# Four shared PSUM banks given out by estimated release instead of in turn, and the MLP's first projections moved by a slot

## The diff under test

Each use of the four shared banks now carries two lengths written into the file: how long TensorE works on it and how long its reading takes after that. With these the Python function runs a clock of its own and gives each piece the bank (or the two neighbours) that this clock says is free first. The order of the work on TensorE does not depend on it. Beside that, the plain MLPs (layers 0, 1 and 3) start one slot earlier, and the norm's transposition of every MLP falls into the slot of the first projection. Where that slot is wide, or lies behind the last slot, the first projection is done whole, as before. Where it is narrow, it is cut in two halves in two slots, each half is copied out of PSUM with its bias at once, and a single gelu over all four blocks follows in SBUF. Four of the sixteen MLP items are cut so: two each of layers 0 and 3. The gated MLP of layer 2 keeps its slot.

```diff
@@ slots of the MLP @@
-def up_slot(i):
-    return attention_out_slot(i - PAIRS) + 3
+def up_slot(i, half=0):
+    at = attention_out_slot(i - PAIRS) + (3 if GLU[layer_of(i)] else 2)
+    return at + half if in_halves(i) else at
+
+
+def in_halves(i):
+    at = attention_out_slot(i - PAIRS) + 2
+    return not GLU[layer_of(i)] and at in QUAD and is_narrow(QUAD[at][0])
+
+
+def down_slot(i):
+    return up_slot(i, 1) + 1

 def norm_slot(i):
-    return up_slot(i) - 1 if is_mlp(i) else FIRST[i] - lead(i) - 1
+    return up_slot(i) if is_mlp(i) else FIRST[i] - lead(i) - 1

 def out_slot(i):
-    return up_slot(i) + 1 if is_mlp(i) else attention_out_slot(i)
+    return down_slot(i) if is_mlp(i) else attention_out_slot(i)
...
@@ the banks @@
+LENGTH = {"mod": 1.2, "heads": 1.0, "heads8": 0.55, "turned": 0.3, "back8": 0.25, "ctx": 0.3, "ctx_norm": 0.3, "ctx_proj": 0.45,
+          "norm": 0.25, "qk": 0.87, "qk8": 0.87, "back": 0.45, "o8": 0.25, "v": 0.43, "v8": 0.45, "out": 1.8, "up": 0.9}
+TAKEN = {"mod": 1.5, "heads": 1.0, "heads8": 0.8, "turned": 1.2, "back8": 0.8, "ctx": 0.6, "ctx_norm": 0.8, "ctx_proj": 0.8,
+         "norm": 1.0, "qk": 1.6, "qk8": 1.3, "back": 0.9, "o8": 1.5, "v": 0.9, "v8": 1.5, "out": 1.5, "up": 2.5}
+WIDE_SCORES, NARROW_SCORES, NARROW_SLOT = 1.0, 0.6, 3.3

 def ring_places():
-    at, there, places = 0, [None] * RING, {}
+    there, free, places, now = [None] * RING, [0.0] * RING, {}, 0.0

     def place(key, banks=1):
-        nonlocal at
-        if at + banks > RING:
-            at = 0
-        places[key] = (at, [there[b] for b in range(at, at + banks)])
-        for b in range(at, at + banks):
-            there[b] = key
-        at = (at + banks) % RING
+        nonlocal now
+
+        at = min((range(r, r + banks) for r in range(RING + 1 - banks)), key=lambda some: max(free[r] for r in some))
+        places[key] = (at, [there[r] for r in at])
+        now = max([now] + [free[r] for r in at]) + LENGTH[key[0]]
+        for r in at:
+            there[r], free[r] = key, now + TAKEN[key[0]]

     place(("mod", 0))
     for n in range(START, END):
+        began = now
...
+        if n in QUAD:
+            now += WIDE_SCORES if n in WIDE_NO else NARROW_SCORES
...
-        for i in up_at(n):
-            for u in range(F // up_group(i)):
-                place(("up", i, u))
+        for i, half in ups_at(n):
+            for u in range(F // 2 if i in GLU_MLP else 1):
+                place(("up", i, half, u))
+        if n in NARROW_NO:
+            now = max(now, began + NARROW_SLOT)
     return places
...
@@ ScalarE @@
+            def take_up(i, half):
+
+                e, c, layer = MLP_ITEM[i], HALVES_MLP[i], layer_of(i)
+                act.wait_ge(up_projected, F * e + F // 2 * (half + 1))
+                if half == 0 and e >= 2:
+
+                    act.wait_ge(out_projected, OUT_NO[MLP_ITEMS[e - 2]] + 1)
+                for u in range(F // 2):
+                    f = F // 2 * half + u
+                    at = layer * 2 * F + f
+                    nc.scalar.activation(hidden[e % 2][:, f, :], ring(("up", i, half, 0))[:, u * W:(u + 1) * W], ACT.Identity,
+                                         bias=small_part("h_b")[:, at:at + 1]).then_inc(up_copied, 1)
+                if half == 1:
+                    act.wait_ge(up_copied, F * c + F)
+                    nc.scalar.activation(hidden[e % 2][:], hidden[e % 2][:], GELU[layer]).then_inc(hidden_ready, F)
...
-                for i in up_at(n):
-                    gelu(i)
+                for i, half in ups_at(n):
+                    if in_halves(i):
+                        take_up(i, half)
+                    else:
+                        gelu(i, half)
...
@@ TensorE @@
-            def mlp_up(i):
+            def mlp_up(i, half):
                 s, p = divmod(i, PAIRS)
                 layer = layer_of(i)
-                pe.wait_ge(weights_loaded[s], 16)
-                pe.wait_ge(hT_ready, NORMT_NO[i] + 1)
-                g = up_group(i)
-                for f in range(F):
-                    if f % g == 0:
-                        dst = await_place(("up", i, f // g))
+                if half == 0:
+                    pe.wait_ge(weights_loaded[s], 16)
+                    pe.wait_ge(hT_ready, NORMT_NO[i] + 1)
+                for u in range(F // 2):
+                    f = F // 2 * half + u
+
+                    if GLU[layer] or u == 0:
+                        dst = await_place(("up", i, half, u))
...
```

More of the change, by code:

```diff
@@ L88 @@
 GLU_MLP = numbered(i for i in MLP_ITEMS if GLU[layer_of(i)])
-START, END = -3, SLOTS + 7
+START, END = -3, SLOTS + 8
 def lead(i):
@@ L98, in attention_out_slot @@
     return FIRST[i] + (QUADS + 1 if is_wide(i) else QUADS + 2)
-def up_slot(i):
-    return attention_out_slot(i - PAIRS) + 3
+def up_slot(i, half=0):
[6 more added lines that the diff above has]
+    return up_slot(i, 1) + 1
 def norm_slot(i):
-    return up_slot(i) - 1 if is_mlp(i) else FIRST[i] - lead(i) - 1
+    return up_slot(i) if is_mlp(i) else FIRST[i] - lead(i) - 1
 def out_slot(i):
-    return up_slot(i) + 1 if is_mlp(i) else attention_out_slot(i)
-def up_group(i):
-    return 1 if GLU[layer_of(i)] else 2
+    return down_slot(i) if is_mlp(i) else attention_out_slot(i)
 def norms_at(n):
@@ L139, in back8_at, with ups_at, downs_at @@
     return [i for i in NARROW_ITEMS if out_slot(i) == n]
[L142 to L147, removed]
+def ups_at(n):
+    return [(i, half) for i in MLP_ITEMS for half in range(2) if up_slot(i, half) == n]
+def downs_at(n):
+    return [i for i in MLP_ITEMS if down_slot(i) == n]
 def outs_at(n):
     return [i for i in ATT_ITEMS if out_slot(i) == n]
-OUT_ORDER = [i for n in range(START, END) for i in outs_at(n) + down_at(n)]
+HALVES_MLP = numbered(i for i in MLP_ITEMS if in_halves(i))
+OUT_ORDER = [i for n in range(START, END) for i in outs_at(n) + downs_at(n)]
 OUT_NO = numbered(OUT_ORDER)
@@ L218, in ring_places @@
             place(("v8", i))
-        for i in outs_at(n) + down_at(n):
+        for i in outs_at(n) + downs_at(n):
             place(("out", i))
-        for i in up_at(n):
-            for u in range(F // up_group(i)):
-                place(("up", i, u))
+        for i, half in ups_at(n):
[3 more added lines that the diff above has]
+            now = max(now, began + NARROW_SLOT)
     return places
@@ L345, in ring, with ring_pair @@
         def ring(key):
-            return ps[:, RING_AT + PLACE[key][0], :]
+            return ps[:, RING_AT + PLACE[key][0][0], :]
+        def ring_pair(key):
+            at = RING_AT + PLACE[key][0][0]
+            return ps[:, at:at + 2, :]
         small_loaded = sem("small_loaded")
@@ L412, in build @@
         up_projected = sem("up_projected")
+        up_copied = sem("up_copied")
         gate_ready = sem("gate_ready")
@@ L438, in taken @@
                 if i in GLU_MLP:
-                    return glu_ready, F * GLU_MLP[i] + key[2] + 1
-                return hidden_ready, F * PLAIN_MLP[i] + up_group(i) * (key[2] + 1)
+                    return glu_ready, F * GLU_MLP[i] + F // 2 * key[2] + key[3] + 1
+                if in_halves(i):
+                    return up_copied, F * HALVES_MLP[i] + F // 2 * (key[2] + 1)
+                return hidden_ready, F * PLAIN_MLP[i] + F // 2 * (key[2] + 1)
             if kind == "ctx":
@@ L653, in take_back, with gelu @@
                                ).then_inc(oT_ready, 1)
-            def gelu(i):
+            def gelu(i, half):
                 e, layer = MLP_ITEM[i], layer_of(i)
-                for f in range(F):
-                    act.wait_ge(up_projected, F * e + (f // up_group(i) + 1) * up_group(i))
+                for u in range(F // 2):
+                    f = F // 2 * half + u
+                    act.wait_ge(up_projected, F * e + (f + 1 if GLU[layer] else F // 2 * (half + 1)))
                     if f == 0 and e >= 2:
@@ L664, in gelu @@
                     bias = small_part("h_b")[:, at:at + 1]
-                    g = up_group(i)
                     if GLU[layer]:
-                        nc.scalar.activation(gate[e % 2][:, f, :], ring(("up", i, f))[:, W:2 * W], GELU[layer],
+                        nc.scalar.activation(gate[e % 2][:, f, :], ring(("up", i, half, u))[:, W:2 * W], GELU[layer],
                                              bias=bias).then_inc(gate_ready, 1)
                     else:
-                        nc.scalar.activation(hidden[e % 2][:, f, :], ring(("up", i, f // g))[:, f % g * W:(f % g + 1) * W], GELU[layer],
+                        nc.scalar.activation(hidden[e % 2][:, f, :], ring(("up", i, half, 0))[:, u * W:(u + 1) * W],
+                                             GELU[layer],
                                              bias=bias).then_inc(hidden_ready, 1)
+            def take_up(i, half):
[11 more added lines that the diff above has]
+                    nc.scalar.activation(hidden[e % 2][:], hidden[e % 2][:], GELU[layer]).then_inc(hidden_ready, F)
```

(42 more changed lines are left out.)

## The program it belongs to

```python
# layer 0 (16 heads of 8); layer 3 has the same form, with a projected context and the tanh form of gelu
h = _ln(x, ln1_w, ln1_b) * (1 + sc1[:, None, :]) + sh1[:, None, :]
q, k, v = jnp.split(h @ Wqkv + bqkv, 3, axis=-1)
x = x + _attn(q, k, v) @ Wos + bos
h = _ln(x, ln2_w, ln2_b) * (1 + sc2[:, None, :]) + sh2[:, None, :]
x = x + _attn(h @ Wq + bq, context @ Wk + bk, context @ Wv + bv) @ Woc + boc
h = _ln(x, ln3_w, ln3_b) * (1 + sc3[:, None, :]) + sh3[:, None, :]
x = x + jax.nn.gelu(h @ W1 + b1, approximate=False) @ W2 + b2
# layer 1 (16 heads of 64): the same form, with rotary q and k in both attentions
q, k = _rope(q, sin, cos), _rope(k, sin, cos)
# layer 2 (16 heads of 64): no rotation, and a gated MLP
a, gate = jnp.split(x @ W1 + b1, 2, axis=-1)
return a * jax.nn.gelu(gate, approximate=False) @ W2 + b2
```

## The kernel as it stood

| | before |
|---|---|
| median of three runs | 799.8 us (798.21 to 802.27) |
| the profiled execution | 798.32 us, its span 796.5 us |
| TensorE (PE) busy | 722.5 us, 91% of the span |
| VectorE (DVE) busy | 505.5 us, 63% |
| ScalarE (ACT) busy | 420.5 us, 53% |
| GpSimd (POOL) busy | 342.4 us, 43% |
| TensorE's granted clock, mean over the span | 0.998 of full speed |
| share of the chain that ended last | PE 76%, DVE 10%, ACT 5%, issue 4%, POOL 3% |

### Its profile

How to read it: one execution, slowest core, us unless ns; L and a number is a source line. 1 busy time by engine, 2 the same in 40 slices (tenths; PEclk the granted TensorE clock), 3 DMA queues, 4 the chain that set the end, 5 groups by cost and what they waited for, 6 DMA issues and landing times.

```text
span 796.5 us, 23985 instructions
## 1 busy us (share of the span) xinstructions
PE 722.5 (91%) x10024; PEld 590.4 (74%) x10024; DVE 505.5 (63%) x884; ACT 420.5 (53%) x828; POOL 342.4 (43%) x565
## 2 busy tenths in 40 slices
PE   5998988899989899899999999999999989888875
PEld 4776666687778778787878888888888877666664
DVE  4699887675765765656535445546445568889761
ACT  2455666556444444546465454445456457455663
POOL 5245335988877877856502201101102314523311
PEclk9999999999999999999999999999999999999999
DMA  8320000000000020000002000000000000000000
GB/s 323 150 105 5 3 2 2 2 2 2 2 1 3 2 107 2 2 2 2 3 9 99 2 2 2 2 2 2 2 2 1 2 2 2 2 2 2 9 8 14
DMA packets 5673, 17.70 MB, mean 22 GB/s; under 512 B 1472, under 2 KB 3776, under 8 KB 4800
## 3 DMA queue, kind: packets, MB, share of 16 engines
q1 hardware_dynamic: 5568, 16.18, 5.5%
HBM read 15.65 MB, written 0.52 MB: 20 GB/s over the span
## 4 chain that ended last, share of the span: by engine, by line
PE 76%; DVE 10%; ACT 5%; issue 4%; POOL 3%; DMA 0%; ACTq 0%; POOLq 0%; DVEq 0%
PE ps L988 9%; PE ps L1157 8%; PE ps L1100 8%; PE ps L1012 7%; PE ps L1136 7%; PE ps L1101 7%; PE ps L956 5%; PE ps L1036 5%; DVE top L814 4%; PE ps L974 4%; DVE shifted L823 4%; PE ps L965 4%; PE ps L1049 3%; PE ps L1000 2%; PE ps L1120 2%
## 5 line engine op out<-in xcount | busy, mean ns | idle before, releaser
L631 ACT ACTIVATE probsT<-ps 128x512 f32<-128x512 f32 x256 | 139.0, 594 | 270.2 <-PE ps L1012 270.1
L814 DVE TENSOR_REDUCE top<-ps 128x8 f32<-128x1024 f32 x128 | 156.6, 1224 | 45.0 <-PE ps L956 26.7
L823 DVE TENSOR_TENSOR shifted<-ps,top 128x1024 f32<-128x1024 f32 x128 | 156.7, 1224 | 4.4
L517 POOL TENSOR_TENSOR var_eps<-mean_var,epsilon 128x2 f32<-128x2 f32 x48 | 9.5, 199 | 268.8 <-DVE mean_var L773 268.8
L572 POOL TENSOR_TENSOR qk<-unrotated,small_sb 128x512 f32<-128x512 f32 x64 | 80.5, 1279 | 45.4 <-ACT unrotated L704 45.3
L988 PEld LDWEIGHTS ps<-v,probsT 128*64 128x64 f32 x2048 | 65.9, 137 | 38.1 <-DVE by_cos L860 16.0
L988 PE MATMUL ps<-v,probsT 128*64 128x65 f32 x2048 | 73.8, 224 | 20.1 <-DVE by_cos L860 10.1
L1012 PE MATMUL ps<-small_sb,shifted 64*128 64x64 f32 x2048 | 90.2, 228 | 0.6
L888 DVE TENSOR_TENSOR xs<-ps,xs 128x256 f32<-128x256 f32 x48 | 20.4, 424 | 104.7 <-PE ps L1157 86.6
L1012 PEld LDWEIGHTS ps<-small_sb,shifted 64*128 64x128 f32 x2048 | 76.1, 140 | 12.7 <-issue 1.6
L587 POOL TENSOR_SCALAR unrotated<-k,small_sb,zero 128x256 f32<-128x256 f32 x64 | 34.8, 561 | 107.9 <-ACT k L721 107.9
(11 more groups left out here) (108 smaller groups left out, 1317.7 us busy)
## 6 DMA issues: line engine op xcount, KB each, us to landing
wide_w<-weights_dram SPq DMA_DIRECT2D x4, 2048.0 KB, 8.2
w_sb<-weights_dram SPq DMA_DIRECT2D x3, 512.0 KB, 11.9
wide_w<-mod_w_dram SPq DMA_DIRECT2D x1, 1408.0 KB, 10.2
small_sb<-small_dram SPq DMA_DIRECT2D x1, 1233.5 KB, 7.2
w_sb<-weights_dram SPq DMA_DIRECT2D x4, 256.0 KB, 11.0
w_sb<-weights_dram SPq DMA_DIRECT2D x1, 768.0 KB, 13.4
xs<-x_dram SPq DMA_DIRECT2D x4, 128.0 KB, 3.1
out_dram<-xs SPq DMA_DIRECT2D x4, 128.0 KB, 1.8
```

Of the source, the lines that this page charges most:

```text
L631: nc.scalar.activation(probsT[k % 2][:, :, HALF * half:HALF * half + HALF], ring(("turned", n, half)).rearrange("p (j n) -> p j n", n=HALF ...
L814: nc.vector.tensor_reduce(top[k % 2][:].rearrange("p (h b) -> p h b", b=NB), score_blocks(), AX.X, ALU.max).then_inc(top_ready, 1)
L823: nc.vector.tensor_tensor(shifted[k % 2][:].rearrange("p (h b) m -> p h b m", b=NB), score_blocks(), top[k % 2][:].rearrange("p (h b) -> p ...
```

## Measured

Run time went up by 1.4%.

The changed kernel took 812.9 us, the median of four runs (809.0 to 813.7), against 800.9 us of the kernel before, also four runs (798.2 to 802.3): a ratio of 1.0142 with a 95% interval of 1.011 to 1.0174. It is slower by 1.4%; 789 us had been forecast. The profiled execution took 813.7 us with a span of 811.8 us, against 796.5 us before, and TensorE's mean granted clock was 0.979 against 0.998. Over all its runs here the kernel before took 798.1 to 802.9 us at mean granted clocks of 0.998 down to 0.989, and its profiled execution is one at the highest of these, so 15.3 us lie between the two profiles where 12.0 us lie between the medians.

The account below looks back on a forecast made before the run. TensorE was taken to bound the wide slots, so only gaps between its matmuls could be won: 799.8 - 13.2 - 2 + 2 + 2 = 788.6, said as 789 us; range 779 to 800 us.

Parts of the forecast that it names:

- 13.2 us of bank waits: apply_probs in wide slots: waits for banks held by the cosine multiplication (10.1 us) and query/key copies (3.1 us) mostly go.
- 2 us more won: apply_probs: perhaps 2 us of the 6.3 us of waits that stand as issue go too.
- 2 us lost to the extra gelu passes of four halved MLPs: Narrow slots: added gelu passes over 1024 columns each put 2 us on the path.
- 2 us lost to new waits: Placing banks by written lengths causes a few new waits, about 2 us.
- 4 us in all, of which I put 2 us on the path: Four halved MLPs in narrow slots: an added gelu pass of about 1 us each, half of the total on the path.
- the way to the other side: Wide slots: apply_probs waits half a back-transposition copy, 0.3 us in each of 64; about 806 us; slower by over 0.5%: 0.08.

## Looking back

### Why the prediction was wrong

The prediction gave 789 us: 13.2 us of bank waits and 2 us more won, 2 us lost to the extra gelu passes of four halved MLPs, 2 us lost to new waits. The kernel took 812.9 us, where the one before took 800.9.

**The main cause: the four halved MLPs.** With these four alone put back (whole, in their old slots) the kernel took 797.1 us, 15.8 us less. In the profiled executions the slots that hold them grew by 12.2 us over the kernel before, and got it back with that edit; most of what else it gained lies in slots 0 to 23 (2.3 us) and in the tail (1.5 us), where the clock fell for a shorter time. The step that failed is "4 us in all, of which I put 2 us on the path". The pass's own duration was right (1.06 us), and no table load was added (31 before and after). But the forecast priced the pass by its duration, and not by when TensorE needs ScalarE in the same slot: it needs the copy of the heads and the exponentials, which stand behind the pass in ScalarE's queue, and at the end the pass's own result. Copies of 0.84 us, a table load of 1.28 us and the pass now come first, in a slot that has become shorter, because half of the first projection moved out of it (3.70 us, 4.62 before). So gelu ends 2.0 us into the following slot, 0.7 us before the change; of these 1.35 us the shorter slot makes 0.92 us, and the copies and the pass (1.90 us in place of 1.57) 0.33 us. TensorE waits 1.7 us in one piece.

What was shown of this, by runs:
- With the pass and its table loads left out, the kernel took 795.3 us and the four following slots shrank from 40.6 to 24.2 us in all (30.7 before the change, where a gelu and its table loads stand there too).
- With the pass moved to the end of the following slot the kernel still took 810.3 us; the wait went to the second projection, which needs the pass. The place in the queue does not save it.
- With the halves kept, but gelu read from PSUM as before (no copies, no pass of its own), the kernel took 801.2 us and the stretches with halves shrank by 5.9 us of the 12.2. The other 6.3 us stay with the halving and the earlier slot. They are the four slots of the first halves, each 1.55 us longer than before: 1.03 us is the half projection that moved there, 0.52 us a wait of TensorE for hT. The slots of the second halves gave back only 1.6 us in all, and the slots behind them grew by as much.
- Keeping the narrow back-transposition off the bank that the late copy of the heads holds gave 811.5 us. The wait stood at the use of one bank; the late copy was the cause, and the next user of a bank met it.

**The clock doubled the price.** In slot 26 of the changed kernel, PE's busy time was 7.60 us at a mean granted clock of 0.83 (the row has the stretch, its length, busy time and instructions of each engine, PE first, then the clock):

```profile
117.93:128.27 10.34, 7.60 (x80) 6.37 (x81) 5.21 (x14) 5.99 (x10) 4.24 (x11) 0.83 0.00 0
```

With the halves kept and gelu from PSUM, the same slot with the same 80 matmuls:

```profile
115.81:123.74 7.93, 6.24 (x80) 5.03 (x82) 5.19 (x14) 5.10 (x11) 2.99 (x6) 1.00 0.00 0
```

So 1.4 of the 2.4 us between the two are matmuls at the lower level. In the four slots behind the halves PE's busy time is 30.9 us, 24.9 before: about 6 of the 10.0 us by which they grew. The record of the clock has no value between 1.0 and 0.5 of full speed, that is 2.4 and 1.2 GHz. The Trainium skill, page "TensorE: Matmul & The Clock Gate", section "Part 1: The HAM clock gate (the "warmup" mystery)", names the same two levels as the states of its clock gate; the trace agrees. The prediction had no term for the clock, which stood at 1.00 nearly everywhere before.

What a fall costs can be read where the waits are the same. In slot 126 of the kernel with the new banks alone, and in that of the kernel with the halved MLPs put back, TensorE had the same two waits (1.1 and 1.4 us) and the same 76 matmuls; in the first the clock fell, and the slot took 1.6 us more:

```profile
765.57:774.65 9.08, 6.70 (x76) 6.01 (x78) 4.37 (x11) 3.88 (x8) 2.68 (x7) 0.81 0.01 2
760.62:768.07 7.45, 5.07 (x76) 4.38 (x78) 4.37 (x11) 3.88 (x8) 1.41 (x5) 1.00 0.01 2
```

Why the clock falls is not shown. In the changed kernel it fell 0.3 to 2.5 us after the end of the wait of 1.5 to 1.7 us in each of the four slots. With gelu from PSUM it did not fall in slot 26 (single waits of 0.6 us at most), nor in slot 126 (two waits of 1.4 us). But a long wait alone does not decide it: slot 126 of the kernel before has the longest single wait of all these, 2.25 us, and kept the full clock,

```profile
768.26 0.68 PE L1157 MATMUL ps<-w_sb,oT 128*128 128x128 f32 x4 [2.25 <-ACT oT L644]
```

and slot 30 kept it behind a wait of 1.5 us, both with the old circle of banks and with the narrow back-transposition on another bank. No run changed the clock by itself.

**The bank waits: right in kind, but others took their place.** The forecast had 13.2 us and 2 us more of them go. The waits of the attention output (`apply_probs`) for the cosine (10.1 us) and for the query and key copies (3.1 us) no longer stand in the list. But all its waits fell only from 20.0 us (10.1, 6.3, 3.1 and 0.5) to 15.0 us (9.4, 4.6, 0.7 and 0.3). The new places wait for ScalarE's copy of the back-transposition, which is the mechanism that the prediction named as the way to the other side, at half a copy in each of 64 slots; it came in 16 waits, 11.5 us in all. Seven of them stand in the list by name (4.6 us), nine under issue. One such wait in layer 2 of the changed kernel:

```profile
424.09 0.59 ACT L682 COPY oT<-ps 128x512 f32<-128x512 f32 x1
...
424.78 1.15 PE L1039 MATMUL ps<-v,probsT 128*64 128x65 f32 x32 [0.77 <-issue]
```

The profile calls it issue, but the attention output had been given the banks of the scores' transposition and of that back-transposition, and it starts 0.1 us after the copy ends. The 6.3 us of issue in the kernel before can be read in the same way: 4.6 us of them are four waits of 1.15 us that end 0.1 us after a gelu of an MLP's first projection, so for the bank that the gelu reads, and only one of that kind (1.25 us) is left after. With the new way to give out banks alone the kernel took 801.1 us, no different from before: the rotary layer won 3.8 us and slots 62 to 95, layer 2 above all, lost 3.6 us. The rest of the rotary layer's 8.3 us came with the moved MLP slots, which the prediction had not counted: with the new slots and the old circle of banks the rotary layer won 4.1 us too, and slots 32 to 95 together 6.6 us, where slots 32 to 95 of the changed kernel won 7.4 us. The waits of the attention output were 18.6 us with the banks alone and 15.7 us with the new slots and the old circle. So the bank waits that the forecast counted as won were replaced, and what was won in the wide slots was won by the moved MLPs.

**Terms that the sum lacked.** The tail lost 4.3 us. The last MLP but one now does its second projection ahead of the last attention's output projection, no longer in the shadow of the last norm:

```profile
791.73 2.02 PE L1101 MATMUL ps<-w_sb,hidden 128*128 128x128 f32 x16
793.59 0.38 PE L1072 MATMUL ps<-small_sb,o 128*128 128x128 f32 x2
...
805.57 3.57 PE L1101 MATMUL ps<-w_sb,hidden 128*128 128x128 f32 x16 [1.02 <-ACT hidden L700]
```

That is the first 2.0 us; 1.6 us more is the last second projection at the lower clock (3.57 us, 2.02 before). With every MLP in its old slot the tail took 24.6 us, as before. The gated MLPs lost 2.6 us in slots 96 and 100, where the norm's transposition now lies in the slot of the projection that needs it (a wait of 0.52 us for hT in each, beside the moved transposition); with the old slots this was gone.

In slots 0 to 23 the changed kernel lost 3.4 us. About 1.1 us of it, 0.36 us in each of slots 13, 17 and 21, comes with the new banks (it was there with the banks alone, and not with the slots alone). Slots 5 and 9, in which the clock fell, grew by 1.5 us together; why it fell there is not settled.

**What stays open.** Why TensorE's clock falls where it does. And where the 6.3 us lie that halving costs without the separate pass was read from the traces alone; no run took the wait for hT away from the first half:

```profile
111.84 1.10 PE L1088 MATMUL ps<-hT,w_sb 128*128 128x256 f32 x4 [0.52 <-ACT hT L739]
```

### What to carry to other kernels

Price an added operation on a side engine by when the main engine needs what stands behind it in that engine's queue, and when it needs the operation's own result, above all where the stage is short; its duration alone tells little. When a buffer wait is taken away, ask who reads the buffer that is used instead and when, for four banks that were waited for stay four banks. Moving work into an earlier slot can help in the stage that has slack and hurt at the ends: look at the last slot by itself.

### What the runs showed of the hardware

In four slots of the changed kernel (9.4 to 10.7 us long) TensorE's granted clock fell to half 0.3 to 2.5 us after a wait of 1.5 to 1.7 us, and about 6 us of the 10.0 us that these slots grew are matmuls at the lower clock (16 matmuls in 2.99 us, 1.95 at the full clock). Waits of 0.6 us at most, two waits of 1.4 us in one slot, and in the kernel before a single wait of 2.25 us left the full clock. With the same two waits of 1.1 and 1.4 us the clock fell in one kernel's slot 126 and not in another's. Which wait is followed by a fall is not settled by these runs.

A table load of ScalarE took 1283 ns in every record. In slot 26 of the changed kernel the copies ahead of it ended at 117.51 us, it began at 117.58, and the operation that needed it began 0.02 us after it ended (118.88 against 117.58 + 1.28). The Trainium skill, page "ScalarE: Activation LUTs", section "What ACT_TABLE_LOAD costs", gives the same 1283 ns and adds a drain of some 1380 ns to every switch. The trace agrees with the first number, and shows no such drain ahead of the load or behind it here.
